# Blocks of rows with the expert weights as the stationary side

**Profile.** How to read it: one execution, slowest core, us unless ns; L and a number is a source line. 1 busy time by engine, 2 the same in 40 slices (tenths; PEclk the granted TensorE clock), 3 DMA queues, 4 the chain that set the end, 5 groups by cost and what they waited for, 6 DMA issues and landing times.

```text
span 552.0 us, 12570 instructions
## 1 busy us (share of the span) xinstructions
PE 492.0 (89%) x4333; PEld 394.7 (71%) x4333; DVE 450.7 (82%) x1009; ACT 382.2 (69%) x1055; POOL 297.6 (54%) x345
## 2 busy tenths in 40 slices
PE   3978567799999999999999999999999884889993
PEld 3866556578788878887888788878887752557752
DVE  5976877788888888888889999989999978676536
ACT  1547766678778877887788778878888864476630
POOL 1111025566666665667666757775777510787730
PEclk9989786899999999999999999999999999799999
DMA  7634862210000000000000000000111321444225
GB/s 268 214 92 126 255 187 80 78 39 2 2 2 3 0 2 3 1 2 1 2 2 1 2 1 1 2 1 2 40 40 40 116 77 40 126 156 97 79 86 167
DMA packets 16560, 33.61 MB, mean 61 GB/s; under 512 B 2957, under 2 KB 9617, under 8 KB 16498
## 3 DMA queue, kind: packets, MB, share of 16 engines
q1 hardware_dynamic: 14290, 27.69, 16.4%
q0 software_dynamic: 2208, 5.12, 3.3%
HBM read 25.46 MB, written 6.16 MB: 57 GB/s over the span
## 4 chain that ended last, share of the span: by engine, by line
PE 74%; DVE 11%; DMA 3%; ACT 3%; issue 3%; SPq 2%; POOL 2%; DVEq 0%; POOLq 0%; ACTq 0%
PE ps L346 58%; PE ps L447 7%; PE ps L498 5%; PE ps L504 2%; DMA ring<-in_wall 2%; PE ps L690 1%; DVE wlo L1056 1%; DMA ring<-sums 1%; POOL rstd L1615 1%; SPq L300 1%; SPq L299 1%; PE ps L671 1%; DVE x_sb L1579 1%; DVE plo L1316 1%; DVE late L1376 1%
## 5 line engine op out<-in xcount | busy, mean ns | idle before, releaser
L1630 POOL TENSOR_SCALAR late<-late,rinv 128x256 f32<-128x256 f32 x128 | 70.9, 566 | 88.8 <-DVE rinv L1173 88.8
L346 PE MATMUL ps<-whi,xq 128*128 128x128 f16 (+1 forms) x512 | 93.7, 250 | 1.9 <-DVE wlo L1056 1.1
L346 PE MATMUL ps<-wlo,xq 128*128 128x128 bf16 (+1 forms) x512 | 90.4, 249 | 0.0
L1621 POOL TENSOR_TENSOR qklo<-q,late 128x512 bf16<-128x512 f32 x64 | 74.2, 1159 | 17.3 <-DVE late L1153 17.3
L826 ACT ACTIVATE late<-ps,negmax 128x256 f32<-128x256 f32 x128 | 59.5, 470 | 34.1 <-DVE negmax L1165 34.1
L1615 POOL TENSOR_TENSOR rstd<-var,mhalf 128x10 f32<-128x10 f32 x32 | 64.1, 2004 | 27.4 <-DVE var L1136 27.4
L729 ACT ACTIVATE q<-ps,aff 128x512 f32<-128x512 f32 (+2 forms) x98 | 71.3, 729 | 8.0 <-PE ps L402 4.4
L346 PE MATMUL ps<-late,vuse 128*128 128x256 f32 x256 | 69.2, 398 | 1.0 <-ACT late L729 1.0
L447 PE MATMUL ps<-cst,xn 128*128 128x128 f32 x320 | 53.4, 284 | 8.0 <-DVE xn L1144 3.4
L346 PE MATMUL ps<-phi,catq 128*128 128x256 f16 x256 | 57.7, 273 | 1.2 <-DVE catq L1207 1.2
L346 PE MATMUL ps<-plo,catq 128*128 128x256 bf16 x256 | 57.6, 272 | 0.0
(11 more groups left out here) (201 smaller groups left out, 1331.7 us busy)
## 6 DMA issues: line engine op xcount, KB each, us to landing
ring<-in_wall SPq DMA_DIRECT2D x16, 512.0 KB, 4.1
ring<-in_ffn SPq DMA_DIRECT2D x11, 512.0 KB, 3.7
ring<-in_wp SPq DMA_DIRECT2D x8, 512.0 KB, 4.4
ring<-sums SPq DMA_DIRECT2D x8, 256.0 KB, 5.0
rows<-stage SPq DMA_DIRECT2D x2, 768.0 KB
x_sb<-in_x SPq DMA_DIRECT2D x1, 1024.0 KB, 5.8
vxhi<-phi SPq DMA_DIRECT2D x8, 128.0 KB, 2.3
vxlo<-plo SPq DMA_DIRECT2D x8, 128.0 KB, 2.4
```

The lines of the kernel that those rows point to most:

```text
L346: return nc.tensor.matmul(o, lhsT, rhs, start=start, stop=stop, **k)
L1621: PL.tensor_tensor(qklo[:, cols], q32[:, cols], qk[:, cols], ALU.subtract).then_inc(s["qlo_done"], 1)
L1630: last = PL.tensor_scalar(prob[:, cols], prob[:, cols], rinv[:, n:n + 1], 1.0, ALU.mult, ALU.mult)
```

**Timings so far.**

| Profile before | |
|---|---|
| time of the profiled execution | 553.8 us |
| its span | 552.0 us |
| busy share: TensorE, VectorE, ScalarE, GpSimd | 89%, 82%, 69%, 54% |
| 476.5 to 485 us (8.5 us): TensorE, VectorE, ScalarE busy | 7.71, 8.23, 6.25 us |
| 505 to 515 us (10 us): TensorE, VectorE, ScalarE busy | 10.00, 6.17, 6.52 us |
| granted TensorE clock, 476.5 to 529.3 us | 1.00 |
| conversion of 1024 weight columns, VectorE | 1.23 us |
| register operations in TensorE's queue, 491 to 515 us | 45 FUSED_REGOPS of 46 ns, 45 ALU_OP of 32 ns |

**Task.**

```
E, F = (8, 176)
FS = 352
TOP_K = 2
scores = jax.nn.sigmoid(xf @ w_router)
top_vals, top_idx = jax.lax.top_k(scores, TOP_K)
...
for e in range(n_experts):
    he = jax.nn.silu(xf @ w1[e]) * (xf @ w3[e])
    out = out + combine[:, e:e + 1] * (he @ w2[e])
shared = jax.nn.silu(xf @ ws1) * (xf @ ws3) @ ws2
return (out + shared).reshape(b, s, h)
```

**Change tried.** The up products of a block take the weights as the stationary side and the rows as the moving side, so that inner values come out transposed, with inner columns on partitions. The 2 x 176 columns are cut into pieces: 128 of w1, 128 of w3, and a last piece of 112 that holds 48 of w1, 16 zeros and 48 of w3, which begin at partition 64. An expert's weights grow from 1216 to 1248 columns. The transposes of inner values go; the gate product becomes two operations, and head and tail are made from the gated values in SBUF.

```diff
-EW = 2 * 2 * F + 2 * H
+FR = F - P
+UPW = 2 * P + 64 + FR
+EW = 2 * UPW + 2 * H
...
-                wait(pe, "g_h", b - 1)
-                for c in range(C):
-                    wc = bass.ds(at_reg[b] + c * 2 * F, 2 * F)
-                    last = split3(bank(2 + b % 2, 2 * F), xhi[b % 2][:, c * P:(c + 1) * P], xlo[b % 2][:, c * P:(c + 1) * P], whi[:, wc], wlo[:, wc], c == 0, c == C - 1)
+                wait(pe, "g_h", 2 * (b - 1))
+                for m, rows in enumerate((P, P, 64 + FR)):
+                    for c in range(C):
+                        wc = bass.ds(at_reg[b] + (c * UPW + m * P), rows)
+                        cols = slice(c * P, (c + 1) * P)
+                        last = split3(bank(2 + b % 2, P, m * P, rows), whi[:, wc], wlo[:, wc], xhi[b % 2][:, cols], xlo[b % 2][:, cols], c == 0, c == C - 1)
                 last.then_inc(s["g_up"], 1)
-
-            def hidden_transposes(b):
-
-                pe.wait_ge(s["g_h"], b + 1)
-                wait(pe, "g_hlo", b - 1)
-                for c in range(2):
-                    last = nc.tensor.transpose(bank(4 + b % 2, P, c * P), hb[b % 2][:, c * P:(c + 1) * P], ident)
-                last.then_inc(s["g_hT"], 1)
...
-                for c in range(2):
-                    wc = bass.ds(at_reg[b] + 4 * F + c * H, H)
-                    last = split3(bank(6 + b % 2, H), hThi[b % 2][:, c * P:(c + 1) * P], hTlo[b % 2][:, c * P:(c + 1) * P], whi[:, wc], wlo[:, wc], c == 0, c == 1)
+                for c, rows in enumerate((P, FR)):
+                    wc = bass.ds(at_reg[b] + (2 * UPW + c * H), H)
+                    cols = slice(c * P, (c + 1) * P)
+                    last = split3(bank(6 + b % 2, H), hThi[b % 2][0:rows, cols], hTlo[b % 2][0:rows, cols], whi[0:rows, wc], wlo[0:rows, wc], c == 0, c == 1)
...
-                if 1 <= b <= BLOCKS:
-                    hidden_transposes(b - 1)
...
-                nc.scalar.activation(sil[b % 2], bank(2 + b % 2, F), ACT.Silu).then_inc(s["g_sil"], 1)
+                nc.scalar.activation(sil[b % 2], bank(2 + b % 2).rearrange("p (m t) -> p m t", m=4)[:, 0:3:2, :], ACT.Silu).then_inc(s["g_sil"], 1)
...
-                copy(hThi[b % 2], bank(4 + b % 2, H)).then_inc(s["g_hhi"], 1)
+                copy(hThi[b % 2], hb[b % 2].rearrange("p c t -> p (c t)")).then_inc(s["g_hhi"], 1)
...
-                V.tensor_tensor(hb[b % 2][:, 0:F], bank(2 + b % 2, F, F), sil[b % 2], ALU.mult).then_inc(s["g_h"], 1)
+                V.tensor_tensor(hb[b % 2][:, 0, :], bank(2 + b % 2, P, P), sil[b % 2][:, 0, :], ALU.mult).then_inc(s["g_h"], 1)
+                V.tensor_tensor(hb[b % 2][0:FR, 1, :], ps[64:64 + FR, 2 + b % 2, 2 * P:3 * P], sil[b % 2][0:FR, 1, :], ALU.mult).then_inc(s["g_h"], 1)
...
-                V.tensor_tensor(hTlo[b % 2], bank(4 + b % 2, H), hThi[b % 2], ALU.subtract).then_inc(s["g_hlo"], 1)
+                V.tensor_tensor(hTlo[b % 2], hb[b % 2].rearrange("p c t -> p (c t)"), hThi[b % 2], ALU.subtract).then_inc(s["g_hlo"], 1)
```

More of the change, by code:

```diff
@@ L194, in build @@
         xg = [phi_flat[:, b * H:(b + 1) * H] for b in range(16)] + [block_cut(H) for b in range(16, BLOCKS)]
-        hb = [flat_sq[:, n * H:(n + 1) * H] for n in range(2)]
-        sil = [flat_sq[:, 2 * H + n * F:2 * H + (n + 1) * F] for n in range(2)]
+        hb = [flat_sq[:, n * H:(n + 1) * H].rearrange("p (c t) -> p c t", c=2) for n in range(2)]
+        sil = [flat_sq[:, (2 + n) * H:(3 + n) * H].rearrange("p (c t) -> p c t", c=2) for n in range(2)]
         xhi, hThi = ([block_cut(H // 2, F16) for _ in range(2)] for _ in range(2))
@@ L215, in build @@
             f_h1 f_h3 f_silu f_h f_hhi f_hlo f_down f_sum f_add
-            rows_out hidden_clear g_xT g_xhi g_xlo g_up g_sil g_h g_hT g_hhi g_hlo g_dn g_y""".split()
+            rows_out hidden_clear g_xT g_xhi g_xlo g_up g_sil g_h g_hhi g_hlo g_dn g_y""".split()
         s = {n: sem(n) for n in names}
@@ L966, in block_silu @@
                 act.wait_ge(s["g_up"], b + 1)
-                wait(act, "g_h", b - 1)
-                nc.scalar.activation(sil[b % 2], bank(2 + b % 2, F), ACT.Silu).then_inc(s["g_sil"], 1)
+                wait(act, "g_h", 2 * (b - 1))
+                nc.scalar.activation(sil[b % 2], bank(2 + b % 2).rearrange("p (m t) -> p m t", m=4)[:, 0:3:2, :], ACT.Silu).then_inc(s["g_sil"], 1)
             def block_hidden_heads(b):
-                act.wait_ge(s["g_hT"], b + 1)
+                act.wait_ge(s["g_h"], 2 * b + 2)
                 wait(act, "g_dn", b - 1)
-                copy(hThi[b % 2], bank(4 + b % 2, H)).then_inc(s["g_hhi"], 1)
+                copy(hThi[b % 2], hb[b % 2].rearrange("p c t -> p (c t)")).then_inc(s["g_hhi"], 1)
             def block_out(b):
@@ L1408, in clear_routing @@
                 for n in range(2):
-                    V.memset(hb[n][:, F:H], 0.0).then_inc(s["hidden_clear"], 1)
+                    V.memset(hb[n][:, 1, :], 0.0).then_inc(s["hidden_clear"], 1)
             dve.wait_ge(s["ld_vx"], 16 * 4 * B)
@@ L1530, in block_hidden @@
                 dve.wait_ge(s["g_sil"], b + 1)
-                wait(dve, "g_hT", b - 1)
+                wait(dve, "g_hlo", b - 1)
                 if b < 2:
                     dve.wait_ge(s["hidden_clear"], 2)
-                V.tensor_tensor(hb[b % 2][:, 0:F], bank(2 + b % 2, F, F), sil[b % 2], ALU.mult).then_inc(s["g_h"], 1)
+                V.tensor_tensor(hb[b % 2][:, 0, :], bank(2 + b % 2, P, P), sil[b % 2][:, 0, :], ALU.mult).then_inc(s["g_h"], 1)
+                V.tensor_tensor(hb[b % 2][0:FR, 1, :], ps[64:64 + FR, 2 + b % 2, 2 * P:3 * P], sil[b % 2][0:FR, 1, :], ALU.mult).then_inc(s["g_h"], 1)
             def block_hidden_tails(b):
                 dve.wait_ge(s["g_hhi"], b + 1)
-                V.tensor_tensor(hTlo[b % 2], bank(4 + b % 2, H), hThi[b % 2], ALU.subtract).then_inc(s["g_hlo"], 1)
+                V.tensor_tensor(hTlo[b % 2], hb[b % 2].rearrange("p c t -> p (c t)"), hThi[b % 2], ALU.subtract).then_inc(s["g_hlo"], 1)
             def sums_out(h):
@@ L1731 @@
         deep = _np.concatenate([w2[f], rest])
-        parts += [w1[0][:, f], w3[0][:, f], w1[1][:, f], w3[1][:, f], deep[:P], deep[P:]]
+        gap = _np.zeros((P, 64 - F + P), w1.dtype)
+        for c in range(C):
+            one, three = w1[c][:, f], w3[c][:, f]
+            parts += [one[:, :P], three[:, :P], one[:, P:], gap, three[:, P:]]
+        parts += [deep[:P], deep[P:]]
     ffn = _np.concatenate(parts, axis=1)
```

**Predicted.** TensorE was taken to bound the steady block stage: 0.14 us gained a block, 2.2 us over 16 blocks, given back almost whole by 1.7 us in the first seven; 553.2 us, 8 in 10 between 549.5 and 559.5 us.

**Outcome.** Change in run time: +3.2%.

The kernel after takes 571.94 us (median of six runs, 569.91 to 573.28) against 554.55 us before on the same chip: a ratio of 1.0318, 95% interval 1.0296 to 1.0339. It is 17.4 us slower. The profiled execution took 572.55 us, with a span of 570.8 us.

A forecast was written before the change was run, and what follows sets the result against it.

The forecast's parts named there:

- eighteen up products start 0.05 to 0.06 us apart: Block stage, TensorE: pairs of weight load and 128-column product keep the pace seen elsewhere in the kernel, 0.09 us more a block.
- the address read shows for another 0.1 us: Block stage, TensorE: reading the next weight address, once hidden behind long products, adds 0.1 us a block.
- 0.99 forecast: Block stage, TensorE: the eighteen up products of 128 columns take about 0.99 us a block.
- strongest way to a slower end: TensorE's queue: 78 ns per address all shows, weight loads wait; block grows 0.35 us, about 562 us. Slower by over 1%: 0.23.
- the inner transposes are worth about 0.33 us of a block: Steady block stage, TensorE: removing the inner transposes, 0.41 us on the chain, saves about 0.33 us allowing for a varying bubble.
- VectorE would take the gain back in the first blocks: First seven blocks, waiting for weights VectorE and ScalarE convert: 0.24 us more a block, 1.7 us in all.
- two gate products: VectorE, each block: the two products of 128 columns take 0.29 us each, against one of 176 columns at 339 ns.
- data did not hold the products: Steady block stage: TensorE is the limit and the chain of waits stays on it, at 2.18 us a block.

**Why the prediction was wrong.**

The prediction said 553.2 us, no change, and the kernel took 571.9 us, 3.2% more. The main cause is that the limit of the block stage passed from the array of TensorE to its instruction queue. The queue needs 2.5 us a block for 24 products in eight groups with two register operations each, and 0.5 us more to read the next block's weight address, about 3.0 us in all; the array needs 2.13. With the read alone left in, the kernel took 554.8 us, with the register operations alone 562.6 us, with neither 554.3 us, with both 571.9 us.

The step that failed was this: eighteen up products start 0.05 to 0.06 us apart, as elsewhere in the kernel, and the address read shows for another 0.1 us. The pace was read from a stretch with fixed addresses, where no register operation stands between the products. The array does keep that pace here when it is let: with one address kept for all blocks, and all 128 rows in the second half of the down products instead of 48, 24 products took 1.66 us. But with a fresh address a group of three products needs two register operations, recorded at 46 and 32 ns, and the queue does them in line with the products. The read showed for 0.5 us and not for 0.1: the gap between up and down products, "issue" in the profile (idle time in which the engine waited for nothing that it shows), was 0.13 to 0.24 us with the operations alone and 0.61 to 0.78 us with the read, because the queue came to the read with no products ahead in the array. The up products themselves took 1.00 to 1.16 us on the chain, against 0.99 forecast. What had to be added up was the queue's time for a block, beside the array's. Before the change it was nearly hidden, with half a microsecond to spare at the read: with one address kept, that kernel took 2.6 us less.

The prediction's strongest way to a slower end had the mechanism half: register operations that show, and weight loads that wait behind them. It put their price at 0.35 us a block, which it does not work out further, and came to 562 us; with those operations and no read the kernel took 562.6 us. That the two agree is in part luck, as the operations are no price on top of the array's time: a block took 2.53 to 2.54 us whether the array needed 1.88 or 2.13. No larger price for the read is named there. Since both stand in one queue, a queue that has become the limit pays for both. Where the array stayed the limit, they cost little: the read alone moved the time by 0.4 us, and with the up products made twice as long, all reads and operations in place, a block went only from 3.05 to 3.09 us.

That the inner transposes are worth about 0.33 us of a block was too high. In the kernel before, with one address kept, they took 0.22 us on the chain; the rest of their 0.41 us went with the read and the register operations. The array gained in the end 0.11 us: with read and operations out of the way the old form needs 1.99 us a block and the new one, with 128 rows in every down product, 1.88. With 48 rows in the second half of the down products, as changed, it needs 2.13: the two switches of the row count leave weight loads bare, 0.25 us a block, which the prediction did not have. In the kernel as changed that costs little (571.2 us with 128 rows), since the queue is slower than the array either way.

That VectorE would take the gain back in the first blocks did not come about. Its two gate products took 0.289 and 0.293 us, as estimated, but from 476.5 to 485 us it was busy for 7.31 us after 8.23 before. The first six blocks took 3.9 us longer, and their chain holds TensorE's products and "issue" and no conversion. With one address kept for all blocks VectorE's conversions and gate products do stand in the chain of the first blocks, until 481 us.

Right was that data did not hold the products: of 13.4 us of idle array ahead of the down products 12.8 wait for "issue", and 0.6 for VectorE.

**What to carry to other kernels.**

Where addresses are worked out at run time, add up the queue's work beside the array's: products, register operations for each fresh address, reads, waits. More and shorter products raise the first and can lower the second, and once the queue has lost its lead, whatever it does appears as "issue" between products, though nothing in it has become longer. Two register operations for every three products of 128 columns, plus a read a block, were too much here; the same products with constant addresses, or longer ones, kept the array fed.

**What the runs showed of the hardware.**

- A fresh address in a register costs TensorE's queue more than the records of its operations. With constant addresses the queue kept up with 2.14 us a block, read included; with fresh addresses it needs 2.99 to 3.06. So eight groups cost at least 0.85 us, 0.11 us a group, where 0.078 is recorded. How much of the difference lies in the operations and how much in the products that use the register is not shown; products that used one kept address were no slower than with constant ones (2.13 us a block both, with the array as the limit). The Trainium skill, PSUM — Partial Sum Buffer, section Engine vs sequencer instructions, tells instructions that the sequencer executes itself apart from those that go to the engine's datapath; the trace agrees, with the register operations and the read on the queue's rows alone. The products behind them wait: the read began at 518.3 us, its check ended at 518.9, and the next product started at 519.21.
- A change of row count leaves a weight load bare. With one address kept for all blocks, a load of 128 rows begins under the product before it, and the first load of 48 rows behind 128 begins only after the loads have been idle for 0.21 us:

```profile
505.15 0.09 PEld L348 LDWEIGHTS ps<-whi,plo 48*128 48x128 f16 x1 [0.21 <-issue]
505.16 0.10 PEld L348 LDWEIGHTS ps<-wlo,plo 48*128 48x128 f16 x1
...
506.25 0.10 PEld L348 LDWEIGHTS ps<-plo,wlo 128*128 x1
...
506.75 0.13 PEld L348 LDWEIGHTS ps<-plo,wlo 128*112 x1
```

The load of 48 rows itself is as long as one of 128 rows (0.09 against 0.10 us). The two switches still cost 0.25 us a block (2.13 against 1.88). The Trainium skill, TensorE: Matmul & The Clock Gate, section Step-by-step: what each phase is for, says that a weight load's time goes by columns and not by rows. For the rows the trace agrees, for the columns it does not: the load of 112 columns in the last line took 0.13 us, the one of 128 columns above it 0.10.
